# Gated linear attention and experts: the two heads of a pair stacked in the rows of the score product

## The chip, the cores and the metric

The kernel runs on one core of a Trainium2 chip. The metric is the device time of one execution in microseconds (us). TensorE is called PE here (its weight loads have a row of their own, PEld), VectorE DVE, ScalarE ACT, GpSimd POOL and SyncE SP. All data is float32.

## The reference, cut to what matters

One layer: adaptive layer norm, gated linear attention over chunks of 64 tokens, an output projection, a second layer norm and a mixture of experts. The change touches only the inside of a chunk. For each of 16 heads (D = 16 features each):

```python
Qh = Q * exp(G - Gbase) * scale              # [b, h, 64, 16]
Kh = K * exp(Gbase - G)
A = where(tril, einsum('bhld,bhsd->bhls', Qh, Kh), 0)
o_intra = einsum('bhls,bhsv->bhlv', A, V)    # scores times values
S_new = S * exp(glast) + einsum('bhld,bhlv->bhdv', Ks, V)
```

## The kernel before, in words

The 2048 tokens go through the attention in four blocks of 512 tokens (8 chunks). A loop over slots s = 0 to 4 overlaps neighbours: in slot s the projections of block s are made, while block b = s-1 gets its scores and its output and block h = s-2 its second norm and router. The order on each engine is the order in which that engine's code is written; the engines meet at semaphores. After the slots come the shared expert's fillers, the routing, 40 expert tiles and the combination.

Channels lie in two groups (`gr`) of 128 partitions, each of four pairs (`j`) of heads: a pair owns 32 partitions, 16 for each head. PE works for a block in this order: gate projection, first half; `scores_first` (four chunks); gate projection, second half; `from_state` (the share of the state, query times `tst`); `scores_second` (the other four chunks); `from_chunk` for the first four chunks; `values`; the transposes and the router of block h; `from_chunk` for the other four; then projections K and Q of block s, the second values, transposes of the keys, the output projection, low-rank gates, and `key_values` (the state's update).

A score product takes the 32 rows of a pair. Its stationary operand (the weights) is 64 keys of a chunk; its moving operand is `qeo`, 128 columns: the 64 queries with the second head's features zeroed, and then with the first head's zeroed. Two chunks (`e`) go to the lower and the upper 64 rows of a bank `at_ps[j]`, one bank for each pair. `scores_first` walks the pairs in the inner loop, `scores_second` in the outer loop with a wait on DVE's `atm_ready` for each pair, since DVE must have emptied that bank. DVE's `mask_scores` copies the lower triangle of each bank into `atm`. `from_chunk` then multiplies with values in `vpad`, in which each head's 16 columns stand beside 16 zeros: 64 rows (keys) by 32 columns, a product for each head, accumulated in `o_ps[e]`.

DVE makes the scaled keys `kh` out of the K projection with one operation for each `gr`, and `qeo` out of the Q projection with two; `qsel` holds the two head masks. POOL adds the halves of `qeo` into `qf`, which `from_state` reads. ACT's `evac_v` empties the value projections into `vpad`. The projections share two PSUM banks in turn: a unit may begin when the unit two places earlier (table `UNITS`) was read, as `released` says.

Of the kernel before, what the change touches and what calls it, by code (L numbers as in the profile page):

```python
# [130 lines left out]
def adaln_moe(nc, x, cT, wmod, wq, wk, wv, wg1, wg2, bg2, wgate, norm_w, wo,  # L131
              router, e_up, e_down, s_up, s_down, out):
    with ExitStack() as ctx:
# [38 lines left out]
        def part(n):  # L172
# [4 lines left out]
        qeo = part(KC * BLK * 2).rearrange("p (g c h l) -> p g c h l", g=KC, c=CPB, h=2)  # L177
        kh = part(KC * BLK).rearrange("p (g n) -> p g n", g=KC)
        qf = part(KC * BLK).rearrange("p (g n) -> p g n", g=KC)

        vpad = part(TPB * KC * NPAIR * 64).rearrange("p (t r w) -> p t r w", t=TPB, r=KC * NPAIR)
# [57 lines left out]
        qsel = sb("qsel", [P, 2])  # L239
# [57 lines left out]
        sg_ready, v_ready, kh_ready, qeo_ready, qf_ready = (  # L297
            sem(n) for n in ("sg_ready", "v_ready", "kh_ready", "qeo_ready", "qf_ready"))
# [22 lines left out]
        def released(key):  # L321
# [8 lines left out]
                "K": [(kh_ready, 2 * blk + j + 1)],  # L330
                "WO": [(woev_done, 2 * blk + j + 1)],
                "Q": [(qeo_ready, 4 * blk + 2 * j + 2)],
# [108 lines left out]
        def _(pool):  # L441
# [41 lines left out]
            for j in range(NPAIR):  # L483
# [3 lines left out]
            g.tensor_scalar(qsel[:, :], pmask[:, :].rearrange("p (h v) -> p h v", v=HEAD)[:, :, 0], SCALE, None,  # L487
                            ALU.mult).then_inc(const_pool, 1)
            g.memset(vpad, 0.0).then_inc(zero_ready, 1)
# [8 lines left out]
            for s in range(NBLK + 1):  # L498
                if s >= 1:
# [7 lines left out]
                if s < NBLK:  # L507
                    for gr in range(KC):
# [83 lines left out]
        def _(act):  # L592
# [43 lines left out]
            def evac_v(s, jj):  # L636
                wait_unit(act, ("V", s, jj))
                for t in range(2):
                    ins = a.activation(free_dims(vpad[:, 2 * jj + t, 0, 0:1], [[64, KC * NPAIR], [48, 2], [1, HEAD]]),
                                       bank(("V", s, jj))[:, t * HID:(t + 1) * HID]  # L640
                                       .rearrange("p (r h v) -> p r h v", h=2, v=HEAD), ACT.Copy)
                ins.then_inc(v_ready, 1)
# [34 lines left out]
            def gate_exps(s):  # L677
                for gr in range(KC):
                    act.wait_ge(r_ready, 2 * s + gr + 1)
                    if s >= 1 and gr == 0:  # L680
                        act.wait_ge(qeo_ready, 4 * s)
                    a.activation(er_neg[:, gr, :], gk[:, gr, :], ACT.Exp, scale=-1.0 / GATE_NORM).then_inc(neg_ready, 1)
# [30 lines left out]
            for s in range(NBLK + 1):  # L713
                b, h = s - 1, s - 2
                if s < NBLK:
                    softplus(s)
# [13 lines left out]
                if s < NBLK:  # L730
                    if b >= 0:
                        act.wait_ge(set_used, 2 * b + 1)
                    else:
                        act.wait_ge(zero_ready, 4)
# [148 lines left out]
        def _(dve):  # L883
# [206 lines left out]
            for s in range(NBLK + 1):  # L1090
# [40 lines left out]
                if s < NBLK:  # L1131
                    for gr in range(KC):
                        wait_unit(dve, ("Q", s, gr))
                        dve.wait_ge(pos_ready, 2 * s + gr + 1)
                        for h_ in range(2):
                            v.scalar_tensor_tensor(
                                out=qeo[:, gr, :, h_, :], in0=bank(("Q", s, gr))[:, :].rearrange("p (c l) -> p c l", c=CPB),
                                scalar=qsel[:, h_:h_ + 1], in1=er_pos[:, gr, :].rearrange("p (c l) -> p c l", c=CPB),
                                op0=ALU.mult, op1=ALU.mult).then_inc(qeo_ready, 1)
# [125 lines left out]
        def _(pe):  # L1265
# [42 lines left out]
            def score(n, q, j):  # L1308

                tl, gr = q // KC, q % KC  # L1310
                r = slice(32 * j, 32 * j + 32)
                for e in range(2):
                    c = 4 * (n % 2) + 2 * tl + e
                    ins = t_.matmul(at_ps[j][CHUNK * e:CHUNK * (e + 1), q * P:(q + 1) * P],  # L1314
                                    kh[r, gr, c * CHUNK:(c + 1) * CHUNK],
                                    qeo[r, gr, c, :, :].rearrange("p h l -> p (h l)"), start=True, stop=True)
                if q == 2 * KC - 1:
# [13 lines left out]
            def scores_second(b):  # L1331

                for j in range(NPAIR):
                    pe.wait_ge(atm_ready, NPAIR * 2 * b + j + 1)
                    for q in range(2 * KC):
# [5 lines left out]
            def from_state(b):  # L1341

                opened = [False, False]
                for t in range(TPB):
                    for gr in range(KC):
                        for e in range(2):
                            c = 2 * t + e
                            if c > 0 or b % BPB > 0:
                                for j in range(NPAIR):
                                    r = slice(32 * j, 32 * j + 32)  # L1350
                                    t_.matmul(o_ps[e][r, o_reg(gr, t)], tst[r, gr, c, :],
                                              qf[r, gr, c * CHUNK:(c + 1) * CHUNK],
# [3 lines left out]
            def from_chunk(b, n):  # L1356

                pe.wait_ge(atm_ready, NPAIR * (n + 1))
                for tl in range(2):
                    t = 2 * (n % 2) + tl  # L1360
                    for gr in range(KC):
                        for h in range(2):
                            q = (tl * KC + gr) * P + h * CHUNK
                            for e in range(2):
                                ks = slice(CHUNK * e, CHUNK * (e + 1))
                                for j in range(NPAIR):
                                    ins = t_.matmul(o_ps[e][32 * j:32 * j + 32, o_reg(gr, t)],  # L1367
                                                    vpad[ks, t, gr * NPAIR + j, 32 * h:32 * h + 32],
# [318 lines left out]
```

## Time and profile before

| | |
|---|---|
| median of three runs | 451.8 us (447.16 to 455.56) |
| the profiled execution's own time | 451.7 us |
| its span, first to last instruction | 450.0 us |
| mean granted PE clock, as a share of full | 0.962 |
| PE busy / weight loads / DVE / ACT / POOL | 90% / 57% / 51% / 31% / 32% |

The own time stands 1.7 us above the span: what lies around the first and the last instruction. A busy share is a mean over stages; which engine holds up which is read from the chain of waits and from single stretches.

### The profile page before, as it was taken

Reading aid. Unit: us, or ns where it says so; the run is one execution under the profiler, and the core shown is the slowest. Engines: PE = TensorE matmul, PEld = TensorE weight load, DVE = VectorE, ACT = ScalarE, POOL = GpSimd, SP = SyncE. Lnnn points to the kernel's source line nnn. Section 1 sums busy time; section 2 is a strip of 40 time slices with the busy share of each in tenths; the row PEclk is TensorE's granted clock in tenths of the full one; section 3 lists DMA queues with packets and bytes.
Section 4 is the critical chain, followed back from the end, with each engine's and each line's share of the span. In section 5 each row is a group of like instructions: output and inputs, shape, how many; then the busy total and the mean of one; then the engine's idle time right before and its main releaser. Section 6 shows DMA issues by size and latency. Waiting matters only on the chain.

```text
span 450.0 us, 9809 instructions
## 1 busy us (share of the span) xinstructions
PE 404.1 (90%) x3860; PEld 256.9 (57%) x3861; DVE 230.5 (51%) x548; ACT 137.4 (31%) x277; POOL 144.3 (32%) x247
## 2 busy tenths in 40 slices
PE   3988889898989998998799999896999999999766
PEld 3444565475547575545554754552677777777344
DVE  3167566699579469221552571221254444444297
ACT  2566627434634422162022302011222222221100
POOL 8304104110510061020000037774166666665100
PEclk9999999999999899699899999997799999999969
DMA  8999000000000000075000012224233333311592
GB/s 267 299 316 238 4 5 0 3 4 4 0 3 3 3 1 4 1 218 170 0 0 0 1 36 105 104 101 131 60 100 115 92 99 90 113 47 44 180 297 84
DMA packets 31332, 37.60 MB, mean 84 GB/s; under 512 B 4279, under 2 KB 28218, under 8 KB 31292
## 3 DMA queue, kind: packets, MB, share of 16 engines
q1 hardware_dynamic: 27836, 28.55, 21.9%
q0 software_dynamic: 3456, 8.48, 5.3%
q8 instruction: 29, 0.48, 0.4%
q14 instruction: 11, 0.09, 0.1%
HBM read 21.10 MB, written 16.96 MB: 85 GB/s over the span
## 4 chain that ended last, share of the span: by engine, by line
PE 68%; DVE 7%; POOL 7%; ACT 6%; issue 6%; DMA 4%; SPq 0%; POOLq 0%; DVEq 0%; ACTq 0%
PE at_ps L1584 11%; PE work L1279 7%; PE work L1599 7%; PE work L1259 7%; POOL xs_sorted L543 7%; PE work L1249 6%; PE work L1453 4%; PE at_ps L1314 3%; PE work L1399 3%; PE at_ps L1568 2%; PE at_ps L1302 2%; PE work L1390 2%; PE o_even L1367 2%; PE o_odd L1367 1%; DMA hs<-in_wmod 1%
## 5 line engine op out<-in xcount | busy, mean ns | idle before, releaser
L1584 PE MATMUL at_ps<-arena 128*128 x160 | 57.4, 482 | 1.3 <-ACT arena L792 1.1
L1259 PE MATMUL work<-sdn_sb,hs 128*128 128x256 f32 x192 | 50.2, 409 | 8.4 <-DVE hs L953 8.4
L543 POOL DMA_INDIRECT xs_sorted<-h2tok,pos_u x32 | 31.8, 994 | 71.9 <-DVE pos_u L879 62.5
L572 POOL DMA_INDIRECT ys_tokens<-er_pos,goal_u x40 | 41.1, 1029 | 36.2 <-POOL goal_u L564 13.2
L1259 PEld LDWEIGHTS work<-sdn_sb,hs 128*128 128x128 f32 x192 | 35.4, 197 | 23.7 <-DVE hs L953 10.9
L953 DVE TENSOR_TENSOR hs<-work,hs 128x512 f32<-128x512 f32 (+1 forms) x24 | 16.6, 691 | 55.8 <-PE work L1249 46.7
L506 POOL TENSOR_TENSOR sq<-sq,sg 128x512 f32<-128x512 f32 x8 | 10.0, 1273 | 97.7 <-issue 97.7
L1599 PE MATMUL work<-arena 88*128 x160 | 41.1, 380 | 0.0
L1584 PEld LDWEIGHTS at_ps<-arena 128*128 128x128 f32 x160 | 31.4, 199 | 13.8 <-issue 4.0
L588 ACT ACTIVATE hs<-work 128x512 f32<-128x512 f32 (+1 forms) x24 | 14.3, 596 | 81.8 <-PE work L1249 70.4
L1249 PE MATMUL work<-h2T,sup_sb 128*128 128x512 f32 x80 | 37.9, 623 | 0.6 <-DVE hs L953 0.3
L796 ACT ACTIVATE arena<-at_ps 128x176 f32<-128x176 f32 x40 | 12.7, 317 | 77.8 <-PE at_ps L1584 77.8
L1599 PEld LDWEIGHTS work<-arena 88*128 88x128 f32 x160 | 27.2, 190 | 2.4 <-issue 0.2
L1249 PEld LDWEIGHTS work<-h2T,sup_sb 128*128 128x128 f32 x80 | 15.2, 197 | 19.7 <-issue 17.4
L1177 DVE TENSOR_SCALAR er_pos<-work,goal 128x256 f32<-128x256 f32 x40 | 19.4, 484 | 10.2 <-issue 8.2
L1031 DVE COPY_PREDICATED arena<-causal,at_ps 128x512 f32<-128x512 uint32 x32 | 20.5, 716 | 4.6 <-PE at_ps L1314 4.6
L1171 DVE COPY arena<-o_even 88x256 f32<-88x256 f32 x20 | 8.4, 421 | 24.5 <-PE o_even L1592 24.5
L1279 PE MATMUL work<-hT,wgate_sb 128*128 128x512 f32 x32 | 17.2, 668 | 3.2 <-DVE kv_in L1071 3.2
L1453 PE MATMUL work<-wo_sb,yT 128*128 128x256 f32 x64 | 16.9, 417 | 3.2 <-DVE yT L1048 2.9
L1568 PEld LDWEIGHTS at_ps<-ident,h2tok 128*128 128x128 f32 x80 | 11.6, 146 | 14.2 <-issue 7.0
L1171 DVE COPY arena<-o_odd 88x256 f32<-88x256 f32 x20 | 8.4, 420 | 21.5 <-PE o_odd L1592 21.5
L1399 PE MATMUL work<-wv_sb,hT 128*128 128x256 f32 x64 | 15.9, 391 | 3.1 <-ACT sg L725 1.7
(212 smaller groups left out, 720.6 us busy)
## 6 DMA issues: line engine op xcount, KB each, us to landing
xs_sorted<-arena SPq DMA_DIRECT2D x10, 522.0 KB, 10.6
h2tok<-xs_sorted SPq DMA_DIRECT2D x20, 261.0 KB, 3.0
arena<-ys_tokens SPq DMA_DIRECT2D x8, 512.0 KB, 7.4
arena<-in_e_up SPq DMA_DIRECT2D x8, 352.0 KB
x_sb<-in_x SPq DMA_DIRECT2D x4, 512.0 KB, 7.0
out_rows<-x_sb SPq DMA_DIRECT2D x16, 128.0 KB, 1.8
arena<-in_e_down SPq DMA_DIRECT2D x8, 176.0 KB
sup_sb<-in_s_up SPq DMA_DIRECT2D x2, 640.0 KB, 4.7
```

Source lines behind the costliest of these rows:

```text
L543: g.indirect_dma_start(out=xs_dram, out_offset=bass.IndirectOffsetOnAxis(ap=pos_u[:, k, t:t + 1], axis=0), in_=h2tok[:, t, :], in_offset=N ...
L572: g.indirect_dma_start(out=ys_dram, out_offset=bass.IndirectOffsetOnAxis(ap=goal_u[:, i:i + 1], axis=0), in_=yout[:, q % 2, u, :], in_offs ...
L1031: v.copy_predicated(atm[:, n % 2, j, :], causal[:, :, :].bitcast(U32).rearrange("p r l -> p (r l)"), at_ps[j][:, :]).then_inc(atm_ready, 1)
L1177: v.tensor_scalar(yout[:, (u // 2) % 2, u % 2, :], work[u % 2][:, 0:HID], goal[:, (u // 2) % XPAIRS, u % 2, 1:2], None, ALU.mult).then_inc ...
L1249: ins = t_.matmul(o[0:m, :], sup_sb[:, k, w, f0:f0 + m], h2T_of[blk][:, k, :], start=(k == 0), stop=(k == KC - 1))
L1259: ins = t_.matmul(o[:, t * HID:(t + 1) * HID], hs[0:m, f, tk], sdn_sb[0:m, f, :], start=(f == 0), stop=(f == FTS - 1))
L1279: ins = t_.matmul(o[:, :], w[:, k, gr * P:(gr + 1) * P], rhs[:, k, :], start=(k == 0), stop=(k == KC - 1))
L1399: ins = t_.matmul(o[:, t * HID:(t + 1) * HID], hT[:, k, tk], wv_sb[:, k, :], start=(k == 0), stop=(k == KC - 1))
L1453: ins = t_.matmul(o[:, t * HID:(t + 1) * HID], yT[:, k, tk], wo_sb[:, k, :], start=(k == 0), stop=(k == KC - 1))
L1568: ins = t_.transpose(at_ps[u % 2][:, k * P:(k + 1) * P], xt[:, u // 2, u % 2, k * P:(k + 1) * P], ident[:, :])
L1584: ins = t_.matmul(at_ps[2 + u % 2][:, 0:2 * FE], xT[:, u % 2, k * P:(k + 1) * P], eup[:, bass.ds(e, 1), k, :].rearrange("p a n -> p (a n)" ...
L1599: ins = t_.matmul(work[u % 2][:, 0:HID], hTe[0:FEH, u % 2, k * P:(k + 1) * P], edn[0:FEH, bass.ds(e, 1), k, :].rearrange("p a n -> p (a n) ...
```

## The change

Rows and columns of the score product are exchanged. The weights are now `khe`, 128 columns: a chunk's 64 keys with the second head's features zeroed, and then with the first head's zeroed. The moving operand is the plain scaled query `qh`, 64 columns. So a score product has 128 rows in PSUM, the pair's two heads one above the other, and there is one for each chunk, pair and group, 64 columns each. There are as many score products as before.

DVE makes `khe` with two operations for each `gr` and `qh` with one. POOL adds the halves of `khe` into `khf`, at the head of its slot, for the key transposes; `from_state` reads `qh` and waits for no sum. `from_chunk` has half as many products: 128 rows (both heads' keys) by 32 columns of `vbd`, in which the values of a pair stand block-diagonally. ACT empties the value projections into `vtok` with one operation in place of two, no longer waiting for `set_used`, and a new `diagonal_v` copies them into `vbd` with four operations of 64 partitions at the head of the next slot. `key_values` reads `vtok`.

```diff
             for s in range(NBLK + 1):
+                if s < NBLK:
+                    for gr in range(KC):
+                        pool.wait_ge(khe_ready, 4 * s + 2 * gr + 2)
+                        g.tensor_tensor(khf[:, gr, :].rearrange("p (c l) -> p c l", c=CPB), khe[:, gr, :, 0, :],
+                                        khe[:, gr, :, 1, :], ALU.add).then_inc(khf_ready, 1)
...
-                        pool.wait_ge(qeo_ready, 4 * s + 2 * gr + 2)
-                        g.tensor_tensor(qf[:, gr, :].rearrange("p (c l) -> p c l", c=CPB), qeo[:, gr, :, 0, :],
-                                        qeo[:, gr, :, 1, :], ALU.add).then_inc(qf_ready, 1)
...
             def evac_v(s, jj):
                 wait_unit(act, ("V", s, jj))
-                for t in range(2):
-                    ins = a.activation(free_dims(vpad[:, 2 * jj + t, 0, 0:1], [[64, KC * NPAIR], [48, 2], [1, HEAD]]),
...
+                a.activation(vtok[:, 2 * jj:2 * jj + 2, :], bank(("V", s, jj))[:, :].rearrange("p (t c) -> p t c", t=2),
+                             ACT.Copy).then_inc(v_ready, 1)
+
+            def diagonal_v(s):
+
+                act.wait_ge(v_ready, 2 * s + 2)
+                if s >= 1:
+                    act.wait_ge(set_used, 2 * s)
...
+                for e in range(2):
+                    rows_e = slice(CHUNK * e, CHUNK * (e + 1))
+                    for h in range(2):
+                        rows_h = slice(CHUNK * h, CHUNK * (h + 1))
+                        ins = a.activation(vbd[rows_h, :, e, :, HEAD * h:HEAD * (h + 1)],
...
             for s in range(NBLK + 1):
                 b, h = s - 1, s - 2
+                if b >= 0:
+                    diagonal_v(b)
                 if s < NBLK:
                     softplus(s)
...
-                        v.tensor_tensor(kh[:, gr, :], bank(("K", s, gr))[:, :], er_neg[:, gr, :], ALU.mult).then_inc(kh_ready, 1)
+                        for h_ in range(2):
+                            v.scalar_tensor_tensor(
+                                out=khe[:, gr, :, h_, :], in0=bank(("K", s, gr))[:, :].rearrange("p (c l) -> p c l", c=CPB),
+                                scalar=ksel[:, h_:h_ + 1], in1=er_neg[:, gr, :].rearrange("p (c l) -> p c l", c=CPB),
...
+                        v.scalar_tensor_tensor(out=qh[:, gr, :], in0=bank(("Q", s, gr))[:, :], scalar=SCALE,
+                                               in1=er_pos[:, gr, :], op0=ALU.mult, op1=ALU.mult).then_inc(qh_ready, 1)
...
             def score(n, q, j):
 
-                tl, gr = q // KC, q % KC
+                ci, gr = q // KC, q % KC
+                c = CPB // 2 * (n % 2) + ci
                 r = slice(32 * j, 32 * j + 32)
-                for e in range(2):
-                    c = 4 * (n % 2) + 2 * tl + e
-                    ins = t_.matmul(at_ps[j][CHUNK * e:CHUNK * (e + 1), q * P:(q + 1) * P],
-                                    kh[r, gr, c * CHUNK:(c + 1) * CHUNK],
-                                    qeo[r, gr, c, :, :].rearrange("p h l -> p (h l)"), start=True, stop=True)
+                ins = t_.matmul(at_ps[j][:, q * CHUNK:(q + 1) * CHUNK], khe[r, gr, c, :, :].rearrange("p h l -> p (h l)"),
+                                qh[r, gr, c * CHUNK:(c + 1) * CHUNK], start=True, stop=True)
...
                 for j in range(NPAIR):
                     pe.wait_ge(atm_ready, NPAIR * 2 * b + j + 1)
-                    for q in range(2 * KC):
+                    for q in range(CPB // 2 * KC):
                         score(2 * b + 1, q, j)
...
+                for ci in range(CPB // 2):
+                    c = CPB // 2 * (n % 2) + ci
+                    t, e = c // 2, c % 2
                     for gr in range(KC):
-                        for h in range(2):
...
+                        q = (ci * KC + gr) * CHUNK
+                        for j in range(NPAIR):
+                            ins = t_.matmul(o_ps[e][32 * j:32 * j + 32, o_reg(gr, t)], vbd[:, t, e, gr * NPAIR + j, :],
+                                            atm[:, n % 2, j, q:q + CHUNK], start=False, stop=True, skip_group_check=True)
                 ins.then_inc(set_used, 1)
```

PE in slot 1, from the second score set to the next K projection, before (a row is the line, the output, the weights and the moving operand, then output rows by columns and the count; `arena` holds all the attention's operands):

```order
L1314 MATMUL at_ps<-arena 64x128 x32
L1367 MATMUL o_even<-arena 32x64 x4
L1367 MATMUL o_odd<-arena 32x64 x4
```

The last two rows alternate until each stands there eight times. The same place now:

```order
L1326 MATMUL at_ps<-arena 128x64 x32
L1378 MATMUL o_even<-arena 32x64 x8
L1378 MATMUL o_odd<-arena 32x64 x8
L1378 MATMUL o_even<-arena 32x64 x8
L1378 MATMUL o_odd<-arena 32x64 x8
L1408 MATMUL work<-wv_sb,hT 128x256 x4
```

Nothing changes its place; the score products are 128 by 64 in place of 64 by 128, and 32 products in place of 64 follow them.

DVE in slot 1 between the keys' eviction and the gated output, before (`unit_full` is PE's end of a unit, `neg_ready` and `pos_ready` ACT's exponentials, `m_ready` POOL's gating product):

```order
L1120 TENSOR_TENSOR arena<-work,er_neg 128x512 [waits neg_ready,unit_full] x2
L890 BN_STATS stats<-x_sb 128x6 [waits ld_x2]
...
L1129 SCALAR_TENSOR_TENSOR nmr<-mv,rstd 128x4 [waits ln1_rstd]
L1136 SCALAR_TENSOR_TENSOR arena<-work,qsel,er_pos 128x8x64 [waits pos_ready,unit_full]
L1136 SCALAR_TENSOR_TENSOR arena<-work,qsel,er_pos 128x8x64
L1136 SCALAR_TENSOR_TENSOR arena<-work,qsel,er_pos 128x8x64 [waits pos_ready,unit_full]
L1136 SCALAR_TENSOR_TENSOR arena<-work,qsel,er_pos 128x8x64
L1048 TENSOR_TENSOR yT<-o_even,sq 128x8x64 [waits m_ready]
```

And now:

```order
L1133 SCALAR_TENSOR_TENSOR arena<-work,ksel,er_neg 128x8x64 [waits neg_ready,unit_full]
L1133 SCALAR_TENSOR_TENSOR arena<-work,ksel,er_neg 128x8x64
L1133 SCALAR_TENSOR_TENSOR arena<-work,ksel,er_neg 128x8x64 [waits neg_ready,unit_full]
L1133 SCALAR_TENSOR_TENSOR arena<-work,ksel,er_neg 128x8x64
L902 BN_STATS stats<-x_sb 128x6 [waits ld_x2]
...
L1145 SCALAR_TENSOR_TENSOR nmr<-mv,rstd 128x4 [waits ln1_rstd]
L1151 SCALAR_TENSOR_TENSOR arena<-work,er_pos 128x512 [waits pos_ready,unit_full] x2
L1060 TENSOR_TENSOR yT<-o_even,sq 128x8x64 [waits m_ready]
```

Two operations moved from behind the layer norm's statistics to ahead of them.

## Rows read from the trace of the kernel before

**Rows 1.** The page: chain that ended last, shares by engine and by line.

```profile
PE 68%; DVE 7%; POOL 7%; ACT 6%; issue 6%; DMA 4%; SPq 0%; POOLq 0%; DVEq 0%; ACTq 0%
```

**Rows 2.** The chain, slot 2: start us, us, what.

```profile
96.21 2.52 PE at_ps L1314 x64
...
108.09 3.65 PE work L1279 x8
111.76 0.69 DVE arena L1120
...
112.77 1.42 DVE stats L890 x4
...
115.31 1.15 ACT sq L702 x2
```

**Rows 3.** Instructions in order: start us, us, engine line, rows*columns of the weights, count.

```profile
91.10 1.28 PE L1314 MATMUL at_ps<-arena 32*64 32x128 f32 x64
96.14 2.59 PE L1314 MATMUL at_ps<-arena 32*64 32x128 f32 x64
104.23 1.86 PEld L1390 LDWEIGHTS work<-rout_sb,h2T 128*128 128x128 f32 x16 [0.94 <-issue]
```

**Rows 4.** By line and shape: busy us, mean ns of one | idle before it.

```profile
L1314 PE MATMUL at_ps<-arena 32*64 32x128 f32 x512 | 15.7, 277 | 0.3 <-issue 0.3
...
L1136 DVE SCALAR_TENSOR_TENSOR arena<-work,qsel,er_pos 128x512 f32<-128x512 f32 x16 | 11.2, 745 | 3.2 <-PE work L1279 3.1
...
L1390 PEld LDWEIGHTS work<-rout_sb,h2T 128*128 128x128 f32 x32 | 3.7, 191 | 1.9 <-issue 0.9 <-ACT h2T L629 0.9
```

**Rows 5.** Stretches: their ends, length, busy us and count of PE, PEld, DVE, ACT, POOL; clock.

```profile
91.10:92.31 1.21, 1.21 (x66) 1.04 (x65) 0.58 (x5) 0.50 (x2) 0.63 (x2) 0.93 0.00 0
94.22:96.14 1.92, 1.92 (x130) 1.83 (x129) 1.88 (x7) 1.80 (x3) 0.00 (x0) 1.00 0.03 9
96.14:98.66 2.52, 2.52 (x71) 2.35 (x65) 2.45 (x3) 0.08 (x1) 0.00 (x0) 1.00 0.00 0
98.66:100.07 1.41, 1.41 (x130) 1.32 (x128) 1.41 (x3) 0.00 (x0) 0.00 (x0) 1.00 0.05 12
```

**Rows 6.** DVE in slot 2, the eviction of the keys.

```profile
110.61 0.67 DVE L1120 TENSOR_TENSOR arena<-work,er_neg 128x512 f32<-128x512 f32 x1
...
111.76 0.69 DVE L1120 TENSOR_TENSOR arena<-work,er_neg 128x512 f32<-128x512 f32 x1 [0.48 <-PE work L1279]
```

**Rows 7.** ACT and POOL in slot 2: what the added copies and sums lie beside.

```profile
86.12 1.06 ACT L673 ACTIVATE za<-za 128x1024 f32<-128x1024 f32 x1
87.21 1.06 ACT L675 ACTIVATE za<-za 128x1024 f32<-128x1024 f32 x1
91.78 0.30 ACT L610 ACTIVATE lnv<-mv,eps_c 128x4 f32<-128x4 f32 x1 [3.52 <-DVE mv L895]
...
117.11 2.52 POOL L506 TENSOR_TENSOR sq<-sq,sg 128x512 f32<-128x512 f32 x2 [25.31 <-issue]
119.58 2.52 POOL L510 TENSOR_TENSOR arena<-arena 128x512 f32<-128x512 f32 x2
```

**Rows 8.** Stretches of small products in slots 1, 2 and 4, columns as in Rows 5.

```profile
106.12:108.02 1.90, 1.59 (x130) 1.36 (x129) 1.76 (x6) 0.00 (x0) 0.00 (x0) 1.00 0.00 0
55.34:58.60 3.26, 2.94 (x70) 2.52 (x64) 1.73 (x3) 0.31 (x1) 0.00 (x0) 1.00 0.03 5
58.60:61.69 3.09, 1.59 (x131) 1.34 (x129) 2.95 (x7) 0.00 (x0) 0.00 (x0) 1.00 0.00 0
173.20:177.08 3.88, 2.15 (x129) 1.93 (x129) 3.81 (x10) 2.27 (x4) 0.00 (x0) 1.00 0.01 4
179.60:181.77 2.17, 2.16 (x131) 1.75 (x129) 2.17 (x4) 0.00 (x0) 0.00 (x0) 0.60 0.00 0
```

**Rows 9.** Stretches around two falls of the granted clock, columns as in Rows 5.

```profile
176.61:180.03 3.42, 3.12 (x107) 2.88 (x111) 3.35 (x6) 0.00 (x0) 0.00 (x0) 1.00 0.02 5
180.03:183.44 3.41, 3.40 (x108) 2.88 (x101) 2.51 (x5) 0.52 (x1) 0.00 (x0) 0.50 0.02 5
```

More of the change, by code:

```diff
@@ L175, in part @@
             return arena[:, taken[0] - n:taken[0]]
[L177 to L181, printed above, removed]
+        khe = part(KC * BLK * 2).rearrange("p (g c h l) -> p g c h l", g=KC, c=CPB, h=2)
+        khf = part(KC * BLK).rearrange("p (g n) -> p g n", g=KC)
+        qh = part(KC * BLK).rearrange("p (g n) -> p g n", g=KC)
+        vtok = part(TPB * HID).rearrange("p (t c) -> p t c", t=TPB)
+        vbd = part(CPB * KC * NPAIR * 32).rearrange("p (t e r w) -> p t e r w", t=TPB, e=2, r=KC * NPAIR)
         tst = part(KC * CPB * 32).rearrange("p (g c n) -> p g c n", g=KC, c=CPB)
@@ L296, in adaln_moe @@
         neg_ready, pos_ready, fac_ready = sem("neg_ready"), sem("pos_ready"), sem("fac_ready")
[L297 to L298 removed]
+        sg_ready, v_ready, khe_ready, qh_ready, khf_ready, vbd_ready = (
+            sem(n) for n in ("sg_ready", "v_ready", "khe_ready", "qh_ready", "khf_ready", "vbd_ready"))
         ktok_ready, kvin_ready, state_ready, decay_ready, tst_ready = (
@@ L637, in evac_v @@
                 wait_unit(act, ("V", s, jj))
-                for t in range(2):
-                    ins = a.activation(free_dims(vpad[:, 2 * jj + t, 0, 0:1], [[64, KC * NPAIR], [48, 2], [1, HEAD]]),
-                                       bank(("V", s, jj))[:, t * HID:(t + 1) * HID]
-                                       .rearrange("p (r h v) -> p r h v", h=2, v=HEAD), ACT.Copy)
-                ins.then_inc(v_ready, 1)
+                a.activation(vtok[:, 2 * jj:2 * jj + 2, :], bank(("V", s, jj))[:, :].rearrange("p (t c) -> p t c", t=2),
[4 more added lines that the diff above has]
+                    act.wait_ge(set_used, 2 * s)
+                else:
+                    act.wait_ge(zero_ready, 4)
+                for e in range(2):
[3 more added lines that the diff above has]
+                        ins = a.activation(vbd[rows_h, :, e, :, HEAD * h:HEAD * (h + 1)],
+                                           vtok[rows_e, :, :].rearrange("p t (r h v) -> p t r h v", h=2, v=HEAD)[:, :, :, h, :],
+                                           ACT.Copy)
+                ins.then_inc(vbd_ready, 1)
             def evac_xT(s):
@@ L1334, in scores_second @@
                     pe.wait_ge(atm_ready, NPAIR * 2 * b + j + 1)
-                    for q in range(2 * KC):
+                    for q in range(CPB // 2 * KC):
                         score(2 * b + 1, q, j)
@@ L1358, in from_chunk @@
                 pe.wait_ge(atm_ready, NPAIR * (n + 1))
-                for tl in range(2):
-                    t = 2 * (n % 2) + tl
-                    for gr in range(KC):
-                        for h in range(2):
[L1363 to L1368, printed above, removed]
-                                                    atm[ks, n % 2, j, q:q + CHUNK],
-                                                    start=False, stop=(h == 1), skip_group_check=True)
+                if n % 2 == 0:
+                    pe.wait_ge(vbd_ready, b + 1)
+                for ci in range(CPB // 2):
+                    c = CPB // 2 * (n % 2) + ci
+                    t, e = c // 2, c % 2
+                    for gr in range(KC):
+                        q = (ci * KC + gr) * CHUNK
+                        for j in range(NPAIR):
+                            ins = t_.matmul(o_ps[e][32 * j:32 * j + 32, o_reg(gr, t)], vbd[:, t, e, gr * NPAIR + j, :],
+                                            atm[:, n % 2, j, q:q + CHUNK], start=False, stop=True, skip_group_check=True)
                 ins.then_inc(set_used, 1)
```

39 lines of the change are left out of this document (14 added, 25 removed).

## The prediction, made before the changed kernel ran

> **What bounds the kernel now.** I read the page's chain first. PE holds 68% of the span [rows 1], so PE's own time is what counts where PE stands on the chain. I then followed the chain through slot 2 [rows 2]. The second score set stands on it with 2.52 us, the K projection with 3.65 us, then DVE's second key eviction (0.69 us), the layer norm's statistics and ACT's logarithms. So there are two ways for this change to reach the end time: the small products on PE, four times over, and the key eviction on DVE. The Q eviction, the values' copies and POOL's sums are not on the chain there. Then I took the score products apart, since nearly all of the change is in them [rows 3 to 5].
>
> **How a score set is paid.** A float32 product leaves two records (512 for 256 score products [rows 4]), each a weight load and a matmul. The first set puts 64 records in 1.28 us, of which 0.28 is the last one's own length [rows 3, 4]; they lie on eight tiles of the array (four row groups, two column halves), eight records each, so a round of all eight costs about (1.28 - 0.28) / 8 = 0.125 us with the start, and some 0.109 us without it (7 rounds in 1.00 us less 0.23 for a first one that also waits for its weights). That is the streaming time of 128 float32 columns; the 64-column loads hide beneath it. What does a record cost when its weights have 128 columns and few columns stream? The router shows it: 16 loads of 128 columns, with 9 columns streamed behind each, take 1.86 us, less the last one's 0.19 us, which makes 15 intervals of 0.111 us [rows 3, 4]. There the load sets the pace. In the change each record loads 128 columns and streams 64. Streaming 64 takes half of 0.109, or 0.055 us, as `from_state` shows (128 records on four tiles are 32 rounds, in 1.92 us: 0.06 each [rows 5]). So a round now costs 0.111 us, set by the load, and there are 16 rounds for each tile in place of 8, as only four tiles are left (the four row groups). Halving the streamed columns buys nothing.
>
> **First score set.** 16 x 0.111 - 8 x 0.109 = +0.90 us for each block. PE needs the whole array next, so it is all on PE's path. Bounds: 0 (a load of 32 rows twice as fast as the router's) and +1.8 (load and stream one after the other: 16 x 0.166 - 0.87).
>
> **Second score set.** Here the pairs lie in the outer loop. One pair's 16 records before lie on two tiles, 8 rounds or 0.87 us; four in turn would be 3.5 us, but the stretch is 2.52 us [rows 5]. So the next pair begins before this one is done: (2.52 - 0.87 - 0.15) / 3 = 0.50 us apart, the 0.15 us being start and end. After 0.50 us some five of eight rounds have begun, with loads one round ahead: 10 of 16 matmuls and 12 of 16 loads. PE thus looks about ten instructions ahead, no further. With one tile for a pair the 12th load begins at 11 x 0.111 = 1.22 us. The set becomes 3 x 1.2 + 16 x 0.111 + 0.15 = 5.5 us, **+3.0 us** for each block. Bounds: 3 x 1.0 (57% of the pair, as before) gives +2.4; no overlap, 3 x 1.78, gives +4.8; full overlap, as in the first set, gives 1.78 + 0.34 - 2.52 = -0.4.
>
> One rule reads otherwise. The Trainium skill, page "TensorE: Matmul & The Clock Gate", section "Part 2: What happens when you issue a matmul", says that PE pulls weight loads of other row groups ahead through a window of 64 instructions. A pair's 32 instructions would fit twice, both sets would take alike and the sum would be that of the first rival below. The trace does not agree: 2.59 us against 1.28 for the same records [rows 3].
>
> **Scores times values.** Before, 128 records in 1.41 us [rows 5]; now 64 records on four column tiles, 16 rounds of 0.056 us plus `from_state`'s overhead (1.92 - 32 x 0.056 = 0.13 us): 1.03 us. That is -0.38 us, twice in a block: **-0.76 us**. Bounds: 0 and -0.9.
>
> **Sum on PE:** 0.90 + 3.0 - 0.76 = +3.14 us a block, +12.6 us in four.
>
> **Keys and queries on DVE.** The key eviction grows from one operation of 0.69 us to two of about 0.745 us (the same form as L1136 [rows 4]). The second half's eviction starts when PE has finished it [rows 6] and now ends 0.7 us later; in slots 1 and 2 statistics, logarithms and row scaling hang on it [rows 2], so **+1.4 us** in all (bounds 0 and 2.2). In slot 0 the single query operation gives the time back before the second value unit, which waits for the Q eviction; in slot 3 no statistics follow. The saved query operations elsewhere lie ahead of a wait for POOL's gating and buy nothing.
>
> **What costs nothing, and its cover.** `diagonal_v` puts four copies of 512 elements on 64 partitions ahead of `softplus`. By L673 (1.06 us for 1024 elements) they take about 0.55 us each, 2.2 us. In slots 2 and 3 ACT is idle for 3.5 us right behind `softplus`, waiting for statistics [rows 7]; in slot 1 it waits for the gate projection and in slot 4 for statistics too. Were that cover gone, it would be 2.2 us a slot. What queues behind it on ACT is `softplus` and the gate's Silu; DVE needs the first only after the second score masks. POOL's two key sums (2.52 us, as L510's) now stand ahead of the gating products, but are done some 1 to 2 us before ACT releases those, and the key transposes wait until after Q and the second values. The query sums no longer stand ahead of the decay factors; those wait for the state anyway. `evac_v` saves about 0.1 us. The masks see a bank only every 1.2 us in the second set, so the last one ends later, but `from_chunk` for that set comes only behind values, transposes and router.
>
> **Stalls that may go.** Five stretches of small products are longer than their records explain: 1.90 and 3.09 against 1.41, 3.26 against 2.52, 3.88 against 1.92, 2.17 against 1.41 [rows 8, 5], 5.6 us together, and the waits that I see in them have no releaser in the profile ("issue"). Small products run through instructions faster than anything else here, so I take them for late instructions. The change drops 256 PE instructions a block and slows the second set. I take half, **-2.8 us**; bounds 0 and -5.6.
>
> **Sum:** 12.6 + 1.4 - 2.8 = +11.2 us on 451.7 us, the profiled execution's own time, which is the median within 0.1 us: 463 us.
>
> **Rivals.**
> (a) *The row groups overlap fully, so the second set costs no more than the first.* It decides for "not slower" once pairs start under about 0.4 us apart. Then a block is 0.90 - 0.4 - 0.76 = -0.26 us; with +1.4 and a smaller relief of stalls, -1.5, the time is 451. For it: row groups do overlap in the first set. Against it: the 0.50 us steps of today.
> (b) *The load does not bind:* 32 rows load faster than the router's 128. Then the first set is unchanged, the second has rounds of 0.056 us, pairs 0.67 us apart and 3 x 0.67 + 0.9 + 0.15 = 3.06 us, +0.54; a block is -0.2 us; with all stalls gone (-5.6) and +1.4 the time is 447. Nothing in the trace shows a load of 128 columns under 0.111 us.
> (c) *The clock falls during the long second set.* PE's granted clock fell to the lower level (1.2 of 2.4 GHz) right after a stretch with the end of `from_state`, the second score set and a first part of `from_chunk`, and stayed there 3.4 us [rows 9]. The new set is twice as long. A fall costs half of such a stretch, 1.7 us; in four blocks up to 6.8: 470. In slots 1 to 3 the same work kept the clock today.
> (d) *Load and stream of a tile don't overlap.* Rounds of 0.166 us: first set +1.8, second some +5.6, so about 3.5 us a block more than forecast, 477. The Trainium skill, same page, section "Part 3: Packing small matmuls — row/col tiling", says that loads overlap running matmuls only in another row group, which is this rival. The trace speaks against it: in the first set a tile's load would come on top of its 0.109 us, and rounds would be 0.16.
>
> **How the numbers follow.** Forecast 0.62, (a) 0.14, (b) 0.07, (c) 0.13, (d) 0.04. Within the forecast the pair step, the relief and the eviction move the time from 456 to 468. The range takes in (a) at its lower end and (c) at its upper: 451 to 471; outside lie (b), (d) and half of what is at the ends. About 2% (9 us) is what a measurement here can tell from no change, so slower means above 461: 0.6 (most of the forecast, (c), (d)); within 2%: 0.36; faster by more, below 443: 0.04, which would need (b) and more relief than the rows hold.
>
> **What would show it.** Right: the first set near 2.2 us, the second near 5.5 with pairs 1.2 us apart, `from_chunk` near 1.05, two key operations of 0.74 us on the chain, ACT's copies followed by idle time. Wrong: score records at under 0.1 us on one tile, a second set under 3 us, or stalls that vanish by more than 5 us; or ACT's copies on the chain.

## The result, and the profile after

The changed kernel takes 478.74 us (median of 10 runs, 472.54 to 479.57) against 451.9 us for the kernel before in the same set (10 runs, 447.16 to 456.58): a ratio of **1.0605, 95% interval 1.0546 to 1.0664**. Ratios here leave out the slow executions that a kernel has now and then, so they can differ from those of the medians. Forecast were 463 us and a range of 451 to 471. It is slower, as forecast, but by more than twice the forecast 11 us, and the time lies above the range. The profiled execution has a span of 474.1 us (450.0 before) and a mean granted clock of 0.931 (0.962).

The chain of waits in slot 2, as in [rows 2]: start us, us, what.

```profile
103.55 7.28 PE at_ps L1326 x64
...
123.26 2.66 DVE arena L1133 x4
...
126.26 1.42 DVE stats L902 x4
```

The second score set still stands on it, with 7.28 us in place of 2.52, and now the whole key eviction with 2.66 us for four operations, where only its second half stood before (0.69 us). Where the 7.28 us come from is seen when the set is cut into stretches (columns as in [rows 5]; the column ahead of the DMA share is the granted clock):

```profile
97.70:99.65 1.95, 1.95 (x66) 1.88 (x65) 1.92 (x8) 1.14 (x2) 1.06 (x1) 1.00 0.01 4
103.48:105.04 1.56, 1.56 (x23) 1.56 (x17) 1.53 (x3) 0.72 (x1) 0.00 (x0) 1.00 0.00 0
105.04:106.43 1.39, 1.39 (x20) 1.39 (x19) 1.35 (x3) 0.00 (x0) 0.00 (x0) 1.00 0.00 0
103.48:108.30 4.82, 4.82 (x61) 4.82 (x54) 4.08 (x7) 0.72 (x1) 0.00 (x0) 1.00 0.00 0
108.30:115.10 6.80, 6.80 (x83) 6.06 (x82) 4.72 (x11) 0.00 (x0) 0.00 (x0) 0.50 0.01 2
110.76:112.62 1.86, 1.86 (x65) 1.69 (x65) 1.61 (x5) 0.00 (x0) 0.00 (x0) 0.50 0.00 0
119.74:120.77 1.03, 1.03 (x65) 0.94 (x64) 0.82 (x3) 0.00 (x0) 0.00 (x0) 1.00 0.00 0
57.91:67.12 9.21, 9.21 (x71) 9.09 (x65) 2.17 (x3) 0.31 (x1) 0.00 (x0) 0.64 0.01 2
103.48:110.76 7.28, 7.28 (x72) 7.16 (x65) 4.80 (x7) 0.72 (x1) 0.00 (x0) 0.83 0.01 2
151.68:159.34 7.66, 7.66 (x72) 7.54 (x65) 4.97 (x7) 0.33 (x1) 0.00 (x0) 0.78 0.01 2
193.59:202.06 8.47, 8.47 (x71) 8.35 (x65) 6.28 (x10) 0.00 (x0) 0.00 (x0) 0.70 0.01 2
```

The first row is the first score set, 1.95 us, against 1.21 in [rows 5]. The next two are the second set's first two pairs: 1.56 us and then 1.39 us from one pair's first load to the next one's. At that pace the set would be 1.56 + 2 x 1.39 + 16 x 0.112 = 6.1 us. But at 108.30 us the granted clock falls to 0.50 (1.2 of 2.4 GHz) and stays there for 6.8 us: the rest of the set, the first share of scores times values behind it, which takes 1.86 us where its twin at full clock takes 1.03, and most of the value projection. PE was busy without a gap before it fell (4.82 of 4.82 us). In the four slots the fall comes 2.6, 4.8, 4.4 and 3.5 us into the set. The last four rows are the second sets of slots 1 to 4: all at a mean clock of 0.64 to 0.83. Before, the two in [rows 5, 8] had 1.00.

All stretches at half clock in slots 0 to 4 of the changed kernel, beside the one from 108.30 us:

```profile
36.60:40.00 3.40, 3.40 (x11) 2.57 (x9) 3.16 (x11) 1.47 (x3) 0.00 (x0) 0.50 1.09 292
60.50:70.70 10.20, 10.20 (x108) 9.64 (x107) 4.95 (x9) 0.00 (x0) 0.00 (x0) 0.50 0.01 2
156.00:162.80 6.80, 6.80 (x89) 6.24 (x88) 3.49 (x6) 0.00 (x0) 0.00 (x0) 0.50 0.01 2
197.00:214.10 17.10, 16.41 (x122) 13.46 (x122) 3.87 (x7) 1.49 (x3) 0.00 (x0) 0.50 0.00 1
241.40:244.80 3.40, 3.25 (x8) 2.62 (x9) 0.10 (x1) 0.00 (x0) 0.00 (x0) 0.50 0.00 0
```

The kernel before, in the same slots, beside the one in [rows 9]:

```profile
87.90:91.30 3.40, 3.40 (x12) 0.88 (x19) 3.26 (x9) 0.36 (x1) 1.27 (x1) 0.50 0.03 7
149.30:152.70 3.40, 3.40 (x5) 1.32 (x6) 1.53 (x13) 3.10 (x9) 0.00 (x0) 0.50 0.02 5
...
186.90:190.30 3.40, 3.40 (x5) 1.35 (x4) 0.00 (x0) 0.60 (x1) 0.00 (x0) 0.50 0.00 0
217.60:221.00 3.40, 3.24 (x8) 2.59 (x9) 0.10 (x1) 0.00 (x0) 0.00 (x0) 0.50 0.00 0
```

That is 47.7 us at half clock now and 17.0 before. The 30.7 us more cost at most half of their length, 15.3 us.

### The profile page after: what moved, and what is told of

Read it like the earlier page. It is cut to its first block, busy times and chain, and to the rows that moved or that the text cites. A ratio compares the mean times of both kernels' runs of the same rounds, so it can differ in the third digit from the quotient of the medians.

```text
span 474.1 us, 8799 instructions
## 1 busy us (share of the span) xinstructions
PE 430.5 (91%) x3348; PEld 286.5 (60%) x3349; DVE 229.9 (49%) x548; ACT 146.2 (31%) x285; POOL 144.6 (30%) x247
## 4 chain that ended last, share of the span: by engine, by line
PE 67%; DVE 11%; POOL 7%; ACT 6%; issue 5%; DMA 4%; SPq 0%; POOLq 0%; DVEq 0%
PE at_ps L1592 11%; PE at_ps L1326 9%; PE work L1607 7%; POOL xs_sorted L544 7%; PE work L1262 6%; PE work L1292 5%; PE work L1272 4%; PE work L1462 4%; PE work L1408 3%; PE at_ps L1576 2%; PE work L1399 2%; PE at_ps L1315 2%; PE o_even L1378 1%; DVE arena L1227 1%; DVE arena L1133 1%
## 5 line engine op out<-in xcount | busy, mean ns | idle before, releaser
L1326 PEld LDWEIGHTS at_ps<-arena 32*128 32x128 f32 x512 | 39.8, 211 | 2.7 <-issue 2.3
L1326 PE MATMUL at_ps<-arena 32*128 32x64 f32 x512 | 41.1, 300 | 0.0
L502 POOL TENSOR_TENSOR arena<-arena 128x512 f32<-128x512 f32 x8 | 10.2, 1271 | 88.9 <-DVE arena L1133 88.8
L1043 DVE COPY_PREDICATED arena<-causal,at_ps 128x512 f32<-128x512 uint32 x32 | 21.5, 719 | 18.3 <-PE at_ps L1326 18.3
L1408 PE MATMUL work<-wv_sb,hT 128*128 128x256 f32 x64 | 19.9, 466 | 3.6 <-DVE arena L1151 1.9
L1408 PEld LDWEIGHTS work<-wv_sb,hT 128*128 128x128 f32 x64 | 14.5, 236 | 9.8 <-DVE arena L1151 4.0
```

What stands on the lines that cost most here:

```text
L1043: v.copy_predicated(atm[:, n % 2, j, :], causal[:, :, :].bitcast(U32).rearrange("p r l -> p (r l)"), at_ps[j][:, :]).then_inc(atm_ready, 1)
L1326: ins = t_.matmul(at_ps[j][:, q * CHUNK:(q + 1) * CHUNK], khe[r, gr, c, :, :].rearrange("p h l -> p (h l)"), qh[r, gr, c * CHUNK:(c + 1) * ...
L1408: ins = t_.matmul(o[:, t * HID:(t + 1) * HID], hT[:, k, tk], wv_sb[:, k, :], start=(k == 0), stop=(k == KC - 1))
```

## The experiments

The theory after the result: the changed kernel is slower because `scores_second` walks the pairs in the outer loop, so that PE works one row group after the other; that makes the set long, and in such a long stretch the clock falls. Its rivals: the products themselves cost more (loads of 128 columns, whatever their order); the clock falls because of the new shape, a long load with little streamed behind it; the added copies or the longer key eviction carry the loss.

**Pairs in the inner loop, in the changed kernel.** The second set is issued as the first one is, behind one wait for all four banks:

```diff
-                for j in range(NPAIR):
-                    pe.wait_ge(atm_ready, NPAIR * 2 * b + j + 1)
-                    for q in range(CPB // 2 * KC):
+                pe.wait_ge(atm_ready, NPAIR * (2 * b + 1))
+                for q in range(CPB // 2 * KC):
+                    for j in range(NPAIR):
                         score(2 * b + 1, q, j)
```

> The changed kernel with the second score set walked like the first: the four pairs in the inner loop, behind one wait for all four masks. Theory (the loss is the order of the loops: one 128-column load after another on one row group, and the clock that falls in that long stretch): the second set falls from 7.3 to 9.2 us to about 1.95 us, as the first set; the clock stays up in it, and values and router behind it are back at full speed; 444 to 453 us, no slower than the kernel before. Rival (the wide products, the eviction of keys or ACT's copies cost the time themselves): the second set shrinks, but the time stays over 460 us.

Measured: 449.74 us, ratio to the kernel before 0.9956 (0.9921 to 0.999). The second sets of slots 1 (a wait falls into it) and 2:

```profile
55.48:58.21 2.73, 2.26 (x70) 2.05 (x65) 0.00 (x1) 0.31 (x1) 0.00 (x0) 1.00 0.00 0
...
93.34:95.28 1.94, 1.94 (x71) 1.87 (x65) 1.87 (x4) 0.71 (x1) 0.00 (x0) 1.00 0.00 0
```

The same 64 records take 1.94 us in place of 7.3 to 9.2, at full clock, and all of the loss is gone. In the profile 20.5 us of the five slots are still at half clock, but none of them in a second set. So the loss is the order of the loops together with the new shape; products, copies, key eviction and sums are all still there. Repeated on another chip, beside the runs below with the copies made twice, with the search moved and with the set issued three times:

> The kernel with the pairs in the inner loop once more, to have its time beside the three others of this set: ratio to the kernel before 0.992 to 0.999, as measured first.

Measured: 451.56 us, ratio 0.9891 (0.9802 to 0.9979), a little under the expected 0.992 to 0.999, most of which its interval covers.

**The same edit in the kernel before**, to see how much of this the new shape has a part in:

> The kernel before with the same change of loops and nothing else. If the loop order is worth the same whatever the layout, the second set falls from 2.52 to about 1.2 us, four times: 445 to 448 us. If instructions then come too late (the small products follow each other even faster), the gain is eaten by waits behind it: 449 to 453 us.

Measured: 450.38 us, ratio 0.9984 (0.9947 to 1.0022), no difference. Its second sets take 1.14 us where no gap falls into them, 1.38 us less than before, 5.5 us in four; most of it is lost again. The idle time of PE's matmuls ahead of score products, state products and scores times values, in the kernel before (line, output and count, shortest/median/longest ns; then what ended the idle time, us, times):

```profile
L1314 PE MATMUL at_ps<-arena x512: 267/268/388, 50.6 to 179.4; 32*64 32x128 f32 x171
  issue: 0.3, 1
L1351 PE MATMUL o_odd<-arena x256: 212/214/238, 53.6 to 176.9; 32*32 32x64 f32 x128
  issue: 1.9, 2
L1367 PE MATMUL o_even<-arena x512: 212/216/313, 58.6 to 192.7; 64*32 64x64 f32 x171
  issue: 1.8, 2
```

And with the pairs in the inner loop:

```profile
L1314 PE MATMUL at_ps<-arena x512: 267/268/319, 51.2 to 176.7; 32*64 32x128 f32 x171
  issue: 0.8, 1
L1351 PE MATMUL o_odd<-arena x256: 212/214/238, 54.3 to 175.6; 32*32 32x64 f32 x128
  issue: 2.2, 2
L1367 PE MATMUL o_even<-arena x512: 212/216/313, 58.3 to 190.0; 64*32 64x64 f32 x171
  issue: 4.8, 5
```

4.0 us of waits without a releaser became 7.8. In the changed kernel these three places have none, and with its pairs inside 0.5 us. The waits grow when the same instructions run faster, and go when there are fewer of them, which fits late instructions; what makes them late no run here shows.

**Pairs by two, in the changed kernel** (outer loop over two pairs, the other two inside, a wait for each two):

> The changed kernel with pairs taken two by two in the second set. Theory: two row groups share the rounds of 0.112 us, the second couple begins some 1.4 us after the first, and the set takes about 3.4 us at the full clock; 452 to 458 us if the clock stays up, 459 to 466 if it still falls in the set. Rival (the pairs' order is not what costs): over 470 us.

Measured: 450.53 us, ratio 0.9943 (0.9892 to 0.9993), better than the expected 452 to 458. The set of slot 2:

```profile
93.19:96.52 3.33, 3.33 (x71) 3.26 (x65) 3.26 (x5) 0.72 (x1) 0.00 (x0) 1.00 0.02 5
```

It is 1.4 us longer than with all pairs inside, as are those of slots 3 and 4 (3.33 us each; slot 1 has 3.48 against 2.73 with a wait in it), and that doesn't show in the time.

**Twice the streamed columns, in the changed kernel's own order** (each second-set product streams 128 columns; the next product overwrites the surplus):

> The changed kernel with its own loop order, but each product of the second set streams 128 columns in place of 64 (the second half is overwritten by the next product, so the result is the same). Loads set the pace at 0.112 us and 128 columns stream in 0.109, so at one clock the set takes as long as it does. If the clock falls because the array streams only half of the time, it now stays up: sets of about 6.2 us, 460 to 467 us. If the clock falls because a single row group works, whatever it streams: as the changed kernel, 474 to 482 us.

Measured: 471.07 us (469.65 to 479.8), ratio 1.0416 (1.0341 to 1.049). The profile is of an execution of 478.92 us, so only its clock is read:

```profile
102.82:109.84 7.02, 7.02 (x71) 6.90 (x65) 4.87 (x7) 0.72 (x1) 0.00 (x0) 0.88 0.01 2
108.20:115.00 6.80, 6.80 (x82) 5.88 (x81) 5.05 (x13) 0.00 (x0) 0.00 (x0) 0.50 0.00 0
```

The clock fell in all four sets (mean 0.73 to 0.88), though twice as much streams. The median time lies between the two expected bands, so taken alone the run is inconclusive, and whether the longer stream shortens the falls stays open. The next two runs ask for shape and order by themselves.

**The old products, twice as many of them.** The kernel before in its own order, with each pair's second-set products issued twice: as long in one row group as the changed kernel, but in the old shape.

```diff
                     pe.wait_ge(atm_ready, NPAIR * 2 * b + j + 1)
-                    for q in range(2 * KC):
-                        score(2 * b + 1, q, j)
+                    for i in range(2):
+                        for q in range(2 * KC):
+                            score(2 * b + 1, q, j, i == 1)
```

> The kernel before in its own order, with each pair's second-set products issued twice, so that PE works as long in one row group after the other as in the changed kernel, but with the old products (64 columns of weights, 128 streamed, two tiles at a time). The set at full clock is then some 3 x 1.42 + 1.74 + 0.15 = 6.1 us in place of 2.52: +14 us. Theory (a long stretch with one row group at work takes the clock down, whatever the products' shape): the granted clock falls in most second sets and the time is about 472 to 480. Rival (it was the new shape, loads of 128 columns with 64 streamed, that took the clock down): the clock stays up in them and the time is 464 to 468.

Measured: 477.61 us (two executions), ratio 1.0554 (1.0449 to 1.066). Sets of slots 1 and 2, and the latter's parts:

```profile
58.39:65.11 6.72, 6.72 (x135) 6.39 (x129) 2.20 (x3) 0.31 (x1) 0.00 (x0) 0.89 0.01 2
101.33:110.59 9.26, 9.09 (x135) 8.52 (x128) 5.59 (x9) 1.51 (x2) 0.00 (x0) 0.68 0.02 4
101.33:104.60 3.27, 3.10 (x69) 2.86 (x66) 3.20 (x6) 1.51 (x2) 0.00 (x0) 1.00 0.02 5
104.60:114.80 10.20, 10.20 (x207) 9.33 (x200) 6.25 (x13) 0.00 (x0) 0.00 (x0) 0.50 0.01 2
```

The clock fell in all four, as in the changed kernel, and the time is nearly the same: the clock falls without the new shape.

**All four row groups for as long.** The changed kernel with pairs inside and the whole second set issued three times (192 records):

> The kernel with the pairs in the inner loop, with the whole second score set issued three times (192 records over all four row groups, about 5.5 us in place of 1.94). Theory (the clock falls when PE works one row group after the other for several us; with all four at work it stays): the granted clock stays up in the second sets, and the time is 449.7 + 4 x 3.6 = 464. Rival (any stretch of 5 us and more with 32-row products takes the clock down, however many row groups work): it falls in most second sets, and the time is 470 or more.

Measured: 464.76 us (two executions), ratio 1.0236 (1.0138 to 1.0335), where 464 us was expected. Second sets of slots 3 and 4, with the first records behind them:

```profile
146.06:152.10 6.04, 6.04 (x230) 5.94 (x224) 3.38 (x5) 0.30 (x1) 0.00 (x0) 1.00 0.02 5
187.70:193.70 6.00, 6.00 (x233) 5.93 (x230) 4.58 (x8) 0.00 (x0) 0.00 (x0) 1.00 0.02 5
```

The sets take 5.5 us (6.6 and 6.0 in slots 1 and 2, where waits fall into them), about what the changed kernel's would take at full clock, and the granted clock is 1.00 in all four; the half clock in the five slots adds up to 17 us, as in the kernel before. With the two runs before: the clock fell in stretches of this length with one row group at work after the other, in either shape, and not with all four at work.

**64 columns of weights.** The changed kernel in its own order, with only the first head's keys as weights; the second head's scores are left out.

```diff
-                ins = t_.matmul(at_ps[j][:, q * CHUNK:(q + 1) * CHUNK], khe[r, gr, c, :, :].rearrange("p h l -> p (h l)"),
+                ins = t_.matmul(at_ps[j][0:CHUNK, q * CHUNK:(q + 1) * CHUNK], khe[r, gr, c, 0, :],
```

> The changed kernel in its own order, with 64 columns of weights in every score product in place of 128 (only the first head's masked keys; the second head's scores are left out). Theory (a load of 128 columns sets the pace of a tile, 0.111 us, and streaming 64 columns takes half): rounds fall to about 0.056 us, the first set from 1.94 to 1.1 us, the pairs of the second set stand 0.7 us apart in place of 1.39, the set takes about 3.1 us in place of 7.3 to 9.2, and the granted clock stays up in it: 478.7 - 4 x 5 - 4 x 0.85 - 3 or so for the work behind, about 452. Rival: a record has a fixed cost of about 0.11 us whatever its weights (or the pace hangs on the rows written): first set 1.94, pairs 1.39 apart, time 478.

Measured: 451.34 us, ratio 0.9953 (0.9905 to 1.0001). First set, a pair step and the second set of slot 2:

```profile
94.53:95.62 1.09, 1.09 (x65) 1.02 (x64) 0.49 (x4) 0.49 (x2) 0.89 (x2) 1.00 0.02 8
...
100.27:101.02 0.75, 0.75 (x21) 0.75 (x19) 0.75 (x1) 0.00 (x0) 0.00 (x0) 1.00 0.00 0
...
99.46:102.79 3.33, 3.33 (x70) 3.26 (x65) 3.26 (x5) 0.09 (x1) 0.00 (x0) 1.00 0.00 0
```

The second set of slot 1:

```profile
57.41:61.17 3.76, 3.76 (x70) 3.64 (x64) 2.18 (x3) 0.30 (x1) 0.00 (x0) 0.88 0.02 4
```

Half the load, with the same 64 columns streamed, gives 0.56 of the first set (1.09 for 1.95) and 0.54 of the pair step (0.75 for 1.39). So the weights' columns set the pace of a tile, which I read as their load (the rows written change with them, and no run parts the two). The set is short again, and its clock stays at 1.00 in slots 2 to 4. In slot 1 it fell 2.8 us into the set, for 6.8 us: a set of this length can lose it too.

**The copies.** With the pairs inside, one of the four block-diagonal copies left (three quarters of the value tile stay zero, and that part of the output is left out):

> The kernel with the pairs in the inner loop (449.7 us), with one of the four block-diagonal value copies of each block left on ACT; the other three quarters of the value tile stay zero, so part of scores times values is left out of the sums (the products themselves all run). The prediction's step: the copies lie beside idle time of ACT and cost nothing, so the time stays at 449.7 within 1. Rival: they stand on the chain ahead of softplus, 3 x 0.55 us in each of four slots: 443.

Measured: 447.95 us, ratio 0.9888 (0.9822 to 0.9953). That is 1.8 us under the first run with the pairs inside, more than the expected 1 and far from the rival's 443; the intervals overlap with both runs that have all copies, 0.9956 and 0.9891. And with all of them made twice:

> The kernel with the pairs in the inner loop, with all block-diagonal value copies made twice, the second time behind a wait for the first: four more operations of 0.55 to 0.64 us on ACT in each of four slots. The prediction's step (they lie beside idle time of ACT, 3.5 us in slots 2 and 3): no change, within 1.5 us of the kernel without the repeat, run beside it. Rival (they stand on the chain through softplus or the gates): 4 x 2.2 to 2.5 us = 9 to 10 us slower, a ratio of about 1.02 to it.

Measured: 450.31 us, ratio 0.9898 (0.9832 to 0.9964), against 0.9891 without the repeat. ACT in slot 2 of that run:

```profile
86.63 5.12 ACT L656 ACTIVATE arena<-arena 64x512 f32<-64x512 f32 x8
...
93.83 0.28 ACT L611 ACTIVATE lnv<-mv,eps_c 128x4 f32<-128x4 f32 x1
```

ACT has no idle time left between `softplus` and the logarithm there, and the time is still the same: the copies cost nothing that can be measured.

**The key eviction.** With the pairs inside, the statistics moved between the two key evictions, and then the top-two search behind them as well:

```diff
                                 op0=ALU.mult, op1=ALU.mult).then_inc(khe_ready, 1)
+                        if gr == 0 and s + 1 < NBLK:
+                            dve.wait_ge(ld_x[s + 1], 16)
+                            ln_stats(0, (s + 1) * TPB)
```

> The kernel with the pairs in the inner loop (449.7 us), and DVE's layer-norm statistics moved from behind the second key eviction to between the two. Theory (the two-part key eviction is on the chain through the statistics, logarithms and ACT's row scaling): ACT's row scaling starts up to 1.9 us earlier in slots 0 to 2, PE's wait of 1.39 us ahead of the second key transposes in slot 2 shrinks to under 0.5, and the time falls by 1 to 3 us, to about 447. Rival 1: the second key eviction, now 2 us later, holds up the second half of the Q projection, since that needs its bank: time 450 to 452, with a new wait of PE on DVE there. Rival 2: the chain there runs over something else: no change, 449.7 within 0.8.

> The kernel with the pairs in the inner loop and the statistics between the two key evictions, and DVE's top-two search (0.95 us in slots 2 and 3) moved from ahead of the key evictions to behind them. Theory (the key eviction on DVE is on the chain; PE's wait of 1.20 us in slot 2 is for the second one): that wait goes and the time falls by 1 to 2 us against the version without the last move (448.2, ratio 0.987): about 446.5, ratio 0.982 to 0.985. Rival (the search, now between the eviction and the norm's second step, holds up ACT's row scaling instead): no gain, ratio 0.987 or above.

Measured: 448.19 us, ratio 0.9868 (0.9777 to 0.9959), and 448.76 us, 0.9893 (0.9834 to 0.9952). The intervals overlap with those of the kernel without these moves, so no gain is shown. PE in slot 2 of the first one:

```profile
112.50 1.98 PE L1292 MATMUL work<-hT,wq_sb 128*128 128x512 f32 x4 [1.20 <-DVE arena L1133]
...
117.16 0.66 PE L1451 MATMUL work<-ident,arena 128*128 128x128 f32 x4 [0.25 <-ACT arena L639]
```

The wait ahead of the second key transposes went from 1.39 to 0.25 us, and the wait of rival 1, on the second key eviction, came in its place with 1.20. In the second version this wait was to go, and 1 to 2 us with it. It did not: 1.07 us are left, and a new wait of 1.21 us, on the query eviction, stands ahead of the second value unit.

```profile
111.50 1.98 PE L1291 MATMUL work<-hT,wq_sb 128*128 128x512 f32 x4 [1.07 <-DVE arena L1131]
...
114.70 1.99 PE L1407 MATMUL work<-wv_sb,hT 128*128 128x256 f32 x8 [1.21 <-DVE arena L1150]
```

DVE bounds this place either way.

The versions of the changed kernel with the pairs inside, or by two, have ratios 0.4 to 1.3% under the kernel before, by intervals that end at 0.9993 or lower. None of them is told apart from the others, and as the kernel before took 447.51 to 459.31 us on the chip of the last runs, I don't call that a gain.

## Why the prediction was wrong, point by point

- **The step that failed: the second score set**, forecast at 5.5 us with pairs 1.2 us apart, +3.0 a block. It measured 9.21, 7.28, 7.66 and 8.47 us. Its working at full clock was near: rounds of 0.112 us (0.111 forecast), pairs 1.39 us apart, 6.1 us, +3.6 a block. What made it fail was that the sum took the clock as it was, a term of nothing for the falls: 47.7 us at half clock came in place of 17.0, up to 15.3 us of the time. The fall stood as rival (c), with 0.13 and 1.7 us a block, because the same work had kept its clock in slots 1 to 3. But the new set is not the same work: it is more than twice as long with one row group at a time. The runs show the fall in every such set, in either shape. And its price was too small: a fall lasts 6.8 to 17.1 us here, not the 3.4 of [rows 9], and reaches into the work behind the set (router 3.43 us in slot 4, 1.85 at full clock).
- **The sum, in its measured terms**, at full clock: second set 4 x 3.6 = +14.4; first set 1.94, 1.95, 1.94 and 2.06 us for 1.14 to 1.21, +3.2; scores times values 8 x -0.38 = -3.0; waits without a releaser -4.0; keys +1.35, slot 0 +0.5. That is +12.5, where +11.2 was forecast, partly by luck: a longer second set and slot 0 stand against a larger relief. The half-clock stretches add up to 15.3. Together up to 27.8; the spans differ by 24.1 and the medians by 26.8.
- **First score set:** forecast +0.90, measured +0.7 to +0.9 (1.94 to 2.06 us, where the prediction's last paragraph has "near 2.2"). Right in the main, and for the reason given: the weights' columns set the pace (64 of them: 1.09 us). That loads of 32 rows cost as much as the router's of 128 rows, against rival (b), is also what the Trainium skill says on the page "TensorE: Matmul & The Clock Gate", section "LDWEIGHTS (loading the stationary operand)": columns count, rows don't. The trace agrees: 0.112 us against 0.111.
- **Scores times values:** forecast 1.03 us, measured 1.03 at full clock. The first of each block lies in the half-clock stretch and takes 1.86, so the gain of 0.76 a block was lost there.
- **Stalls:** -2.8 taken, -4.0 found. The relief was larger than taken, within its bounds. One of the five stretches was misread: 179.60 to 181.77 us had a granted clock of 0.60 and PE busy for 2.16 of 2.17 us [rows 8], so its 0.76 us were clock and not a wait. That instructions come late is not shown.
- **Keys on DVE:** +0.7 in slots 1 and 2. From the first K record to the first output-projection record it is 13.78 to 14.45 us and 14.19 to 14.87: right. **Slot 0 was missed.** The query operation did not give the time back: it stands behind the statistics and a wait for ACT, and PE's second value unit waits longer and then runs at half clock. Before, and after:

```profile
35.61 1.99 PE L1399 MATMUL work<-wv_sb,hT 128*128 128x256 f32 x8 [1.33 <-DVE arena L1136]
```

```profile
36.09 3.34 PE L1408 MATMUL work<-wv_sb,hT 128*128 128x256 f32 x8 [1.86 <-DVE arena L1151]
```

- **What costs nothing:** the copies' cover held, shown best by the run with eight. They take 0.63 us each (0.55 forecast). POOL's sums were not tried apart, but with the pairs inside the whole rest of the change costs nothing.
- **The other rivals:** (a), row groups that overlap across pairs, did not come: the next pair began after 12 to 13 of 16 rounds. The trace of the changed kernel disagrees too with the window of 64 instructions, which the prediction set beside this rival from the Trainium skill (same page, section "Part 2: What happens when you issue a matmul"): a pair leaves 32 records, and yet no load of the next pair begins before 13 of its own 16 have. (d), load and stream one after the other, would give rounds of 0.166 us; they are 0.112.

## What to carry to other kernels

Of a small float32 product count the larger of its two operands' columns, for each tile by itself (0.109 us for 128 streamed, 0.112 for 128 loaded, about half for 64 of each): exchanging 64 and 128 halves the number of tiles in use and saves nothing. Issue such products so that neighbours go to different row groups: the same 64 records took 1.94 us in one order and 7.3 to 9.2 in the other. (In the kernel before, whose sets are shorter, the same edit gained nothing.) Where a stretch that works one row group after the other grows to twice its length, forecast the clock anew, and price a fall by all the work that it may reach, not by the stretch alone.

## What the runs showed of the hardware that was not expected

- The granted clock fell to 0.50 while PE was busy without a gap (4.82 of 4.82 us ahead of the fall). The Trainium skill, same page, section "Loop structure matters more than you think", holds that dense, back-to-back matmuls keep PE warm and waits make it cold. Here the trace differs: one row group after the other, without a wait, and the clock fell in all 12 second sets of the three kernels that ran it for 6 us or more; in four sets of 5.5 us with all row groups it did not. Shorter sets in that order are not safe: it fell in one of four of 3.3 us (64 columns of weights) and, in the kernel before, right behind the one in slot 4 [rows 9]. What in that order makes the difference was not taken apart further.
- In the kernel before, 5.5 us saved in the score sets came back as 3.8 us of waits without a releaser among the small products. Late instructions would explain it, and no run here shows that they are the cause.
- The matmul of a tile hides beneath the next load on the same tile: 64 columns streamed cost nothing beside a load of 128 (rounds of 0.112 us, where one after the other would be 0.166), and with 128 streamed the rounds were as long.
